# The second pass of a graph layer: TensorE's queue laid out a set at a time instead of a group at a time

**Profile.** How to read it: one execution, slowest core, us unless ns; L and a number is a source line. 1 busy time by engine, 2 the same in 40 slices (tenths; PEclk the granted TensorE clock), 3 DMA queues, 4 the chain that set the end, 5 groups by cost and what they waited for, 6 DMA issues and landing times.

```text
span 3369.2 us, 39414 instructions
## 1 busy us (share of the span) xinstructions
PE 2449.4 (73%) x12138; PEld 925.8 (27%) x12138; DVE 1396.2 (41%) x2303; ACT 971.7 (29%) x1601; POOL 1742.9 (52%) x1838
## 2 busy tenths in 40 slices
PE   4667666656767657776666776666766899999998
PEld 3412121111222212222222222222221433344448
DVE  4422222224232323232222233222322799888977
ACT  3312112112111211121221121111211555555646
POOL 6566556565655656555556655555666122222220
PEclk7878788777888878888787888787887899999999
DMA  8456565566565656556556665566665699999975
GB/s 231 156 180 200 183 199 193 172 223 210 194 192 177 199 194 213 187 186 202 187 194 218 191 194 191 190 202 210 217 205 193 232 349 347 343 342 341 346 260 154
DMA packets 273158, 741.18 MB, mean 220 GB/s; under 512 B 47735, under 2 KB 101541, under 8 KB 272944
## 3 DMA queue, kind: packets, MB, share of 16 engines
q1 hardware_dynamic: 192224, 526.86, 44.3%
q0 software_dynamic: 77856, 210.89, 21.2%
q10 hardware_dynamic: 2864, 0.86, 0.1%
HBM read 501.63 MB, written 236.81 MB: 219 GB/s over the span
## 4 chain that ended last, share of the span: by engine, by line
PE 30%; issue 27%; POOL 13%; SPq 12%; another core or an unknown queue 6%; DVE 6%; DMA 5%; ACT 1%; DVEq 0%; POOLq 0%; ACTq 0%
POOL sums L644 13%; PE psum L1474 6%; PE psum L1381 6%; PE psum L1493 6%; SPq L529 6%; PE psum L1324 3%; DMA late<-m_d 3%; DVE sums L1082 2%; SPq L526 2%; PE psum L1504 2%; SPq L528 2%; PE psum L1573 2%; DMA sums<-P_d,late 1%; PE psum L1432 1%
## 5 line engine op out<-in xcount | busy, mean ns | idle before, releaser
L644 POOL DMA_INDIRECT sums<-P_d,late x1569 | 1489.2, 949 | 989.6 <-issue 454.4
L1381 PE MATMUL psum<-late,sums 128*128 128x512 f32 x1660 | 996.1, 719 | 375.1 <-issue 227.8
L1082 DVE TENSOR_TENSOR sums<-psum,sums 128x1024 f32<-128x1024 f32 x392 | 475.5, 1221 | 1674.5 <-DMA sums<-P_d,late 770.7
L732 ACT ACTIVATE sums<-sums 128x1024 f32<-128x1024 f32 x416 | 438.5, 1055 | 1953.1 <-remote 792.9
L1381 PEld LDWEIGHTS psum<-late,sums 128*128 128x128 f32 x1660 | 330.4, 221 | 1032.7 <-issue 785.7
L1324 PE MATMUL psum<-sums,ones 128*32 128x512 f32 x830 | 500.9, 687 | 128.6 <-ACT sums L732 90.4
L1327 PE MATMUL psum<-sums,ones 128*32 128x512 f32 x830 | 509.1, 694 | 37.3 <-issue 37.0
L1326 PE MATMUL psum<-sums,ones 128*32 128x512 f32 x830 | 504.7, 690 | 26.9 <-issue 26.7
L1325 PE MATMUL psum<-sums,ones 128*32 128x512 f32 x830 | 501.2, 688 | 12.5 <-issue 12.3
L1125 DVE TENSOR_TENSOR late<-late,psum 128x1024 f32<-128x1024 f32 (+1 forms) x407 | 482.8, 1213 | 34.6 <-DMA late<-m_d 32.5
L673 POOL TENSOR_TENSOR late<-dst_f,iota 128x384 f32<-128x384 f32 (+1 forms) x139 | 115.3, 830 | 381.7 <-PE psum L1493 377.3
(11 more groups left out here) (217 smaller groups left out, 2039.9 us busy)
## 6 DMA issues: line engine op xcount, KB each, us to landing
m_d<-sums SPq DMA_DIRECT2D x415, 512.0 KB
late<-m_d SPq DMA_DIRECT2D x406, 512.0 KB, 5.5
sums<-in_ea_main SPq DMA_DIRECT2D x103, 512.0 KB
sums<-P_d,late POOLq DMA_INDIRECT x1569
sums<-P_d SPq DMA_DIRECT2D x1536, 1.0 KB
P_d<-sums SPq DMA_DIRECT2D x24, 512.0 KB
nodes<-in_x SPq DMA_DIRECT2D x24, 256.0 KB
late<-in_x SPq DMA_DIRECT2D x24, 256.0 KB, 3.2
```

What stands on the lines that cost most here:

```text
L644: pool.indirect_dma_start(out=m_s[s][0:r, k * L:(k + 1) * L], out_offset=None, in_=P1_d, in_offset=bass.IndirectOffsetOnAxis(ap=idx[0:r, G ...
L732: act.activation(q_s[g % Q_SLOTS][0:r, 0:w], m_s[g % M_SLOTS][0:r, 0:w], ACT.Square).then_inc(s_q, 1)
L1082: dve.tensor_tensor(m_s[s][0:r, 0:w], ps_m[place_m[g]][0:r, 0:w], m_s[s][0:r, 0:w], ALU.add).then_inc(s_m, 1)
L1381: ins = pe.matmul(ps_m[place_m[g]][:, 2 * i * L:2 * (i + 1) * L], ea[:, i * P:(i + 1) * P], W1c[:, :], start=True, stop=g not in xg_no, sk ...
```

**Timings so far.**

| | before |
|---|---|
| median of 3 runs | 3375.61 us (3371.34 to 3390.56) |
| the profiled execution: its time, its span | 3370.77 us, 3369.2 us |
| TensorE busy | 2449.4 us, 73% |
| VectorE busy | 1396.2 us, 41% |
| GpSimd busy | 1742.9 us, 52% |
| ScalarE busy | 971.7 us, 29% |
| loads of `m_d` in the second pass | 406 of 512 KB, median 5.5 us from issue to landing |
| VectorE's clips (L1125) in the span, idle before them | 407, 34.6 us, of it 32.5 us for DMA |
| one add of a window (L1163, at 2903.47 us) | 0.42 us |
| eight instructions of spreading four tiles (L1432), in the chain | 1.09 us |

**Task.**

```python
h = jnp.concatenate([x[row], bcol[row], edge_attr], axis=1)      # x is h; bcol is zero; edge_attr has 64 columns
h = jax.nn.relu(_bn(h @ W1 + b1, g1, be1))                       # 256 wide, statistics over all edges
ssum = jax.ops.segment_sum(h, col, num_segments=x.shape[0])
cnt = jax.ops.segment_sum(jnp.ones((h.shape[0],), h.dtype), col, num_segments=x.shape[0])
agg = ssum / jnp.maximum(cnt, 1.0)[:, None]
h2 = jnp.concatenate([x, bcol, agg], axis=1)                     # 385 wide
h2 = jax.nn.relu(_bn(h2 @ W2 + b2, g2, be2))                     # statistics over all nodes
return jax.nn.relu(h2 @ W3 + b3)                                 # added to the layer's x
```

**Modification.** TensorE's loop of the second pass goes over sets. In each it issues the slot sums of all three groups, then the node sums of the set before, then inverse counts and empty marks where a block has them, two of the products (one, once a block), and the odd rows. The inverse counts of a block are spread at once instead of in two halves. The marks of empty nodes and the one-hot columns that spread them are bf16 instead of float32. The bias of the nodes is computed in set 1 instead of after group 2, and VectorE applies it after group 6 instead of group 4. ScalarE's, VectorE's and GpSimd's loops keep their order but for the set in which a block is initialised.

```diff
--- before.py
+++ after.py
@@ -71,9 +71,6 @@
 
         return [(t, b * BN_ + t * P, min(P, N - b * BN_ - t * P)) for t in range(ceil_div(block_nodes(b), P))]
 
-    def halves(b):
-        return ceil_div(len(tiles_of(b)), 2)
-
     def groups_of(s):
         return range(s * SG, min(NG, (s + 1) * SG))
 
@@ -99,28 +96,30 @@
         due.append(max(last_set(b), due[-1] + 5) if due else last_set(b))
     LAST = due[-1] + 10
 
-    PRODUCT_STEP = (8, 9, 11, 12, 14, 15, 17, 18, 20)
+    PRODUCT_SET = (2, 3, 3, 4, 4, 5, 5, 6, 6)
     ROW_SET = (4, 7, 7)
-    FIRST = SG * due[0] - 2
-    early_at = [0] + [g for g in range(SG, FIRST) if g % SG == 0 or g % (2 * SG) == 2]
-    EARLY = len(early_at)
-    init_at = {early_at[b] if b < EARLY else SG * due[b - 2] + 6: b for b in range(NB)}
-    first_odd = [g for g in range(4, FIRST) if g not in init_at]
-    first_odd_at = {g: [b for b in range(NB) if b * len(first_odd) // NB == i] for i, g in enumerate(first_odd)}
-    halves_at = {SG * due[b] - 2 + 3 * h: (b, h) for b in range(NB) for h in range(halves(b))}
-    odd_at = {SG * due[b] + 4 + 3 * k: (b, k) for b in range(NB) for k in range(1, KC)}
-    product_at = {SG * due[b] + PRODUCT_STEP[u]: (b, u) for b in range(NB) for u in range(3 * KC)}
-    init_set = {}
-    for g, b in sorted(init_at.items()):
-        init_set.setdefault(g // SG + (g % SG == 2), []).append(b)
+    STAT_SET = (5, 8, 9)
+    early_set = [s for s in range(due[0] - 1) for _ in range(2 - s % 2)]
+    EARLY = len(early_set)
+    empty_set = [early_set[b] if b < EARLY else due[b - 2] + 2 for b in range(NB)]
+    empties, inverses, products, odds = ({} for _ in range(4))
+    for b in range(NB):
+        empties.setdefault(empty_set[b], []).append(b)
+        inverses.setdefault(due[b] - 1, []).append(b)
+        for u in range(3 * KC):
+            products.setdefault(due[b] + PRODUCT_SET[u], []).append((b, u))
+        for k in range(1, KC):
+            odds.setdefault(due[b] + 1 + k, []).append((b, k))
+        odds.setdefault(2 + b * (due[0] - 2) // NB, []).append((b, 0))
+    rows_done = {due[b] + q: [(b, c) for c in range(KC) if ROW_SET[c] == q] for b in range(NB) for q in ROW_SET}
     scale_set = {due[b]: b for b in range(NB)}
-    rows_done = {due[b] + q: [(b, c) for c in range(KC) if ROW_SET[c] == q] for b in range(NB) for q in ROW_SET}
-    inits_before = {g: sum(at < g for at in init_at) for g in halves_at}
-    scales_before = {g: sum(SG * due[b] < g for b in range(NB)) for g in init_at}
     scaled_at = {due[b] + 3: b for b in range(NB)}
-    stats_at = {SG * (due[b] + (5, 8, 9)[c]) + 1: (b, c) for b in range(NB) for c in range(KC)}
-    assert len(set(product_at) | set(init_at) | set(odd_at) | set(halves_at)) == (3 * KC + KC) * NB + len(halves_at)
-    assert len(stats_at) == KC * NB and NB <= SPAN and all(b == 0 or s < first_set(b) + 2 for s in init_set for b in init_set[s])
+    stats_at = {SG * (due[b] + STAT_SET[c]) + 1: (b, c) for b in range(NB) for c in range(KC)}
+    empties_before = {b: sum(empty_set[i] < due[b] - 1 for i in range(NB)) for b in range(NB)}
+    inverses_before = {b: sum(due[i] - 1 <= empty_set[b] for i in range(NB)) for b in range(NB)}
+    assert len(stats_at) == KC * NB and NB <= SPAN and len(inverses) == NB and due[0] >= 3
+    assert all(due[b] + PRODUCT_SET[-1] < LAST for b in range(NB))
+    assert all(b == 0 or empty_set[b] < first_set(b) + 1 for b in range(NB))
 
     P1_d = nc.dram_tensor("P1_d", (N, L), F32, kind="Internal").ap()
     m_d = nc.dram_tensor("m_d", (NG, P, GT * L), F32, kind="Internal").ap()
@@ -314,7 +313,9 @@
         g1_col, be1_col = sb("g1_col", [P, 2]), sb("be1_col", [P, 2])
         bn_col = sb("bn_col", [P, 5, 2])
         MEAN, VAR, SD, RS, SHIFT = range(5)
-        cnt_s = sb("cnt_s", [NH, 2, P])
+        cnt_s = sb("cnt_s", [NH, P])
+        cnt_e = sb("cnt_e", [NH, P], BF16)
+        ident_b = sb("ident_b", [P, P], BF16)
         bn2_st = sb("bn2_st", [P, KC, NB, 6])
         bn2_mv = sb("bn2_mv", [P, KC + 1, 2])
         bn2 = sb("bn2", [P, 4, KC + 1])
@@ -762,7 +763,7 @@
 
             def scale_rows(b):
                 n = block_nodes(b)
-                act.wait_ge(s_inv, sum(halves(i) for i in range(b + 1)))
+                act.wait_ge(s_inv, b + 1)
                 if b:
                     act.wait_ge(s_n0, b)
                 act.activation(scale_bc[:, 0:n], ps_bc[:, 0:n], ACT.Copy).then_inc(s_scale, 1)
@@ -808,7 +809,7 @@
                     if s + 1 < NS:
                         select_slots(s + 1)
                         place_slots(s + 1)
-                    for b in init_set.get(s, []):
+                    for b in empties.get(s - 1, []):
                         init_block(b, AHEAD if b >= AHEAD_FROM else 0)
                     if s in scale_set:
                         scale_rows(scale_set[s])
@@ -1089,11 +1090,12 @@
                 if g + 7 in xg_no:
                     gathered_scale(xg_no[g + 7])
             def use_counts(time):
-                dve.tensor_scalar(cnt_s[:, 1, :], ps_cnt[0:NH, 0:P], 1.0, None, ALU.max).then_inc(s_cntmax, 1)
+                dve.tensor_scalar(cnt_s[:, :], ps_cnt[0:NH, 0:P], 1.0, None, ALU.max).then_inc(s_cntmax, 1)
                 dve.wait_ge(s_cntmax, time)
-                dve.tensor_scalar(cnt_s[:, 0, :], ps_cnt[0:NH, 0:P], 0.5, None, ALU.is_lt)
-                dve.reciprocal(cnt_s[:, 1, :], cnt_s[:, 1, :]).then_inc(s_cnts, 1)
-
+                dve.tensor_scalar(cnt_e[:, :], ps_cnt[0:NH, 0:P], 0.5, None, ALU.is_lt)
+                dve.reciprocal(cnt_s[:, :], cnt_s[:, :]).then_inc(s_cnts, 1)
+
+            dve.tensor_copy(ident_b[:, :], ident[:, :])
             dve.wait_ge(s_cnt, COUNT_STEPS + 1)
             use_counts(1)
 
@@ -1171,7 +1173,7 @@
                         clip(m2_of(g), rows(g), tiles(g)).then_inc(s_r, 1)
                     if g == 1:
                         columns()
-                    if g == 4:
+                    if g == 2 * SG:
                         shift_bias()
                     if g == AHEAD + 2:
                         dve.wait_ge(s_l1, AHEAD)
@@ -1427,9 +1429,9 @@
                         ins = pe.matmul(ps_bias[:, c:c + 1], w, t_col[:, h:h + 1], start=(h == 0), stop=(h == 1))
                 ins.then_inc(s_biasm, 1)
 
-            def spread(out, row, b, t0, nt):
-                for t, _, r in tiles_of(b)[t0:t0 + nt]:
-                    ins = pe.matmul(out[:, t * P:t * P + r], ident[0:NH, 4 * b + t:4 * b + t + 1].to_broadcast([NH, P]),
+            def spread(out, row, one_hot, b):
+                for t, _, r in tiles_of(b):
+                    ins = pe.matmul(out[:, t * P:t * P + r], one_hot[0:NH, 4 * b + t:4 * b + t + 1].to_broadcast([NH, P]),
                                     row[:, 0:r], start=True, stop=True)
                 return ins
 
@@ -1440,13 +1442,13 @@
                     pe.wait_ge(s_init, taken_by[-1] + 1)
                 if scaled:
                     pe.wait_ge(s_scale, scaled)
-                spread(ps_empty[b], cnt_s[:, 0, :], b, 0, 4).then_inc(s_empty, 1)
-
-            def inverse_counts(b, h, started):
+                spread(ps_empty[b], cnt_e, ident_b, b).then_inc(s_empty, 1)
+
+            def inverse_counts(b, started):
                 pe.wait_ge(s_init, started)
                 if b:
                     pe.wait_ge(s_scale, b)
-                spread(ps_bc, cnt_s[:, 1, :], b, 2 * h, 2).then_inc(s_inv, 1)
+                spread(ps_bc, cnt_s, ident, b).then_inc(s_inv, 1)
 
             def odd_rows(b, k):
                 pe.wait_ge(s_oddw, 1)
@@ -1505,23 +1507,22 @@
                                         place[:, s % 3, :], start=True, stop=True)
                     ins.then_inc(s_seg, 1)
 
-                for g in range(SG * LAST):
-                    if g < NG:
-                        slot_sums(g)
-                    if g == 2:
+                for s in range(LAST):
+                    if s < NS:
+                        for g in groups_of(s):
+                            slot_sums(g)
+                    if 1 <= s <= NS:
+                        node_sums(s - 1)
+                    if s == 1:
                         node_bias()
-                    if g % SG == 1 and 0 < g // SG <= NS:
-                        node_sums(g // SG - 1)
-                    if g in init_at:
-                        empty_nodes(init_at[g], scales_before[g])
-                    if g in halves_at:
-                        inverse_counts(*halves_at[g], inits_before[g])
-                    if g in product_at:
-                        product(*product_at[g])
-                    for b in first_odd_at.get(g, []):
-                        odd_rows(b, 0)
-                    if g in odd_at:
-                        odd_rows(*odd_at[g])
+                    for b in inverses.get(s, []):
+                        inverse_counts(b, empties_before[b])
+                    for b in empties.get(s, []):
+                        empty_nodes(b, inverses_before[b])
```

(7 more changed lines are left out.)

**Forecast.** TensorE's queue set the second pass's pace before; afterwards loads allow 4.34 us a set and VectorE's way about 4.5. So 4.50 us a set in place of 4.57, about 9 us less: 3366 us, range 3348 to 3392 us.

**After the run.** The kernel needs nearly the same time, 0.47% more.

The changed kernel takes 3393.07 us (median of 42 runs, 3370.91 to 3414.18), the kernel before 3376.63 us (42 runs beside them, 3357.38 to 3405.75). The ratio is 1.0047 with a 95% interval of 1.0031 to 1.0062: a small loss, about 16 us, clear of noise.

A forecast was written before the change was run, and what follows sets the result against it.

The forecast's parts named there:

- the ring: Second pass: from VectorE's add, two clips, third slot sums and node sums, some 4.1 us, or 4.75 us with statistics.
- the queue of TensorE: Second pass: grouping like work and bf16 marks cut TensorE's demand by about 0.6 us to 4.0 us a set.
- VectorE's add would wait for node sums: Second pass: the add waits until all three slot sums of the next set and the node sums are through; no separate size.
- VectorE then runs one group ahead: Second pass: VectorE runs one group ahead of TensorE where it ran two ahead; no separate size.
- the average of the ring: Second pass: with statistics in about three sets of five, the way from the add averages about 4.5 us a set.
- the loads were only a floor: Second pass: a DMA share of 1.00 instead of 0.95 leaves 4.34 us a set, at most some 30 us gained.
- The strongest rival: Second pass: buffers come free three at a time, loads bunch, engines wait in turn; 4.75 us a set, 3400 us.
- the outcomes within 0.5%: Whole kernel: chances 0.32 faster by over 0.5%, 0.44 within 0.5%, 0.24 slower by over 0.5%.
- the tail: End of the kernel: stays neutral, no time gained or lost.
- The later node bias: Second pass: computing and applying the node bias later stays neutral.
- The saving of 0.7 us a block: Second pass, TensorE: empty marks in bf16 save an estimated 0.7 us a block, 0.13 us a set.

**Why the prediction was wrong.**

The forecast was 3366 us, 9 us faster; measured were 3393.07 us against 3376.63, a ratio of 1.0047 (1.0031 to 1.0062). The loss lies in the second pass, which from its tenth clip to its last took 644.8 us instead of 625.8, 4.75 us a set instead of 4.61. Its main cause is a ring of waits between VectorE and TensorE that the new place of the node sums closed. The forecast saw the ring, but took its average length as the whole price of a set, 4.50 us, with nothing on top.

**Right: the queue of TensorE does get cheaper, to about 4.0 us a set.** With VectorE's add of a window moved behind the second clip and loads of half size, TensorE's changed order runs at 4.11 us a set, and TensorE is busy for 92 to 93 of 100 us of it. The order is worth having; its gain was not collected.

**Right: that VectorE's add would wait for node sums that come later, and that VectorE then runs one group ahead.** This is the main cause of the outcome. The node sums of a set now stand behind all three slot sums of the next; the add waits for them, the last clips wait for the add, the third slot sums wait for a clip, and the node sums wait for the third slot sums. Moving the node sums alone to after the second slot sums brought the second pass from 644.8 to 623.3 us, level with the 625.8 us of before, and the total to 1.0016 of before (0.9992 to 1.0040). Moving them late in the kernel before, and nothing else, cost 11.2 us of pass and 0.26% of the total (0.05% to 0.48%). With loads of half size, which take the DMA engines down to a share of 0.54, the changed kernel was still 26.7 us slower than the kernel before with such loads, and opening the ring by moving only VectorE's add took 67.9 us off; these three runs were executed once each.

**Wrong: that the average of the ring is what a set costs.** This is the step that failed: 4.50 us a set was forecast and 4.75 measured. The average itself came out, by luck. With loads of half size the ring shows bare: 4.21 us in most sets without statistics, where the forecast had 4.1, and 4.80 with them, where it had 4.75; but statistics come in 67 of 137 sets and not in three of five, so that the two give 4.50 again. It is a floor to which single sets add. Sets that spread inverse counts take 4.69 us by TensorE's own queue (node sums at 2905.49 and 2910.18 us with half loads, and no wait for a clip between): the changed kernel spreads the counts of a block at once, 0.89 us in one set. I had averaged such sets away. In a ring with no slack each set costs the longer of VectorE's way and TensorE's way, and a set that has less to do on TensorE pays nothing back. With these sets, and with what a lower clock cost in some, the pass at half loads took 4.61 us a set. That alone makes the changed kernel no faster than the one before, whose pace was 4.61 too and not the 4.57 that the forecast had from the rate of its loads.

**Wrong: that the loads were only a floor.** The forecast took 4.34 us a set at a DMA share of 1.00 as a bound below and added nothing above it. A late load adds to such a ring: in one set with statistics that took 5.12 us for the ring's 4.80, a clip waited 0.22 us for its load. Full loads cost the changed kernel 19.4 us over half loads (644.8 against 625.4), which makes 4.75 of 4.61. They cost the kernel before 27.1 us as well (625.8 against 598.7), so they raise both and don't explain the difference between the two kernels; they help explain the wrong sign, as the forecast had them in the pace of before and not in that of the changed kernel. They also bear on why moving the add alone brought no clear gain with full loads (635.8 us, but 1.0055 of before): behind the ring lay the feed. With a product put back between the second and the third slot sums as well, the pass took 612.1 us and the kernel 0.9963 of before (0.9939 to 0.9987).

**The strongest rival had the pace right and the reason only in part.** For the case that buffers come free three at a time, loads bunch and both engines wait in turn, the forecast had 4.75 us a set and 3400 us. The pace is 4.75 us, but bunched loads are not what separates the changed kernel from the one before, as the difference stays with half loads; that the figures meet is luck. The loss of 0.47% falls among the outcomes within 0.5%, which had a chance of 0.44, and the time lies 1 us outside the range of 3348 to 3392 us.

**The clock is not what starts it, but it has a share in the loss, for which the forecast had no term.** Before the change the granted clock was 1.00 in all but one of the 22 windows of 25 us from 2700 to 3250 us; after it, it fell to 0.86 to 0.97 in ten. The two levels are 1.2 and 2.4 GHz, so these windows are mixtures, and what went before them was a TensorE with gaps (about 85 of 100 us busy). The Trainium skill, page "TensorE: Matmul & The Clock Gate", Part 1, "What's actually happening", says that the gate's default is the throttled state and that activity releases it. The trace agrees in direction: the densest queue, the kernel before with half loads, busy for 496.64 of 500 us, has 1.00 throughout. The ring costs time without the clock: late node sums in the kernel before cost 11.2 us at a clock of 0.99 in both passes, and with a product between the slot sums nearly all sets with statistics took the ring's 4.80 us at a clock of 1.00. Nor does this clock make the pass slow without the ring: with the node sums moved back the pass took 623.3 us at 0.97. What the clock adds was not measured by a run of its own. An estimate from the traces: with half loads the changed kernel stood at 1.2 GHz for 33.2 us of the timed sets, and the 16 sets concerned took 7.6 us more than 4.21 or 4.80 each, 0.23 us for each us at that level. By that the 57.9 us at 1.2 GHz in the changed kernel's pass cost some 13 us, and the 10.2 us in the pass before at least 2 and, as TensorE sets the pace there, at most 5. So the clock can hold about half of the 19.0 us that were lost, as a consequence of the gaps that the ring makes.

**Right: the tail.** From the last clip to the end it is 101.5 us where it was 101.7. The later node bias did no harm that shows: the nine clips ahead of the tenth took 14.7 us where they took 17.7. No run moved the bias by itself.

**What to carry to other kernels.**

Before reordering one engine's queue, follow each semaphore once around: if engine A waits for B's piece and B waits, through something queued ahead of that piece, for A's next, the two run in a ring whose length is a sum, and making one side cheaper gives nothing. Work out the ring for each kind of iteration, take the longer way in each instead of an average, and price on top what the ring has no slack for: late loads, and the clock that an engine with gaps is granted. Put the piece that another engine waits for ahead of those slot sums, products or copies that nobody waits for soon, and when two limits stand within a few per cent of one another, as ring and feed did here, expect that removing one alone shows nothing.

**What the runs showed that I had not expected.**

- The loads mattered though the DMA engines, at a share of 0.95 with 345 GB/s, were not quite full: halving the bytes took 27.1 us off the kernel before, though its TensorE was already busy for 483.13 of the 500 us from 2700 us on. VectorE's wait for loads there was 25.6 us in those 500, about as much as was lost. The run with half loads is a single execution.
- The granted clock fell with short waits alone. In the changed kernel TensorE's longest wait for a clip between 2700 and 3200 us was 1.6 us, and windows of 25 us at 0.86 appeared. The kernel before had one wait of 1.9 us and an average of 1.00 over those 500 us. What decides between them these runs don't show.
- The same order of TensorE's instructions can be 16% apart in pace by feed and one add: 644.8 us with full loads and the early add, 557.5 us with half loads and the late one.
- In the spread of empty marks, bf16 takes half the instructions of float32 (four for four tiles instead of eight); in the queue of the changed kernel the four stand from 2921.30 to 2921.53 us, 0.23 us, where eight in float32 took 0.89 us (2906.93 to 2907.82). The saving of 0.7 us a block that I had estimated was there, but a ring that VectorE's way sets gives it no way into the time.
